# Degrees and gathered sums of the first 384 columns among the last counts; level 1's upper weights on ScalarE; layer norm and own products in other places

## The edit

It loads and stores the last 113 rows of `x` as 112 rows and 1 row. It moves the layer norm's statistics ahead of VectorE's third `hot_pair`, the transposes to between pairs 16 and 20 of TensorE, and the products `ys` and `own0` to earlier pairs. ScalarE takes level 0's upper weights in other places. The degrees and the two gathered sums of columns 0 to 383 stand around TensorE's last pair of units; the degrees now lie in `g_ps` banks, are copied to `cnt_f` by ScalarE, and VectorE scales from the bank. For level 1, ScalarE takes the upper weights in place of GpSimd, and GpSimd's iota `iota_key` follows the split. The diagonal of the degrees is taken after the first two `ut_lower`. `w_split` now counts two for level 0.

The diff, cut to its core (moves of single calls among the pairs are partly left out):

```diff
+EVEN = LAST // 16 * 16
...
+        def z0_bank(i):
+            cols, _ = part(i)
+            return (bank[2], bank[3], bank[0], bank[1])[i][:, 0:cols.stop - cols.start]
+
+        def cnt_bank(h):
+            (a, b) = HALVES[h]
+            return g_ps[h][:, 0:b - a]
...
-            sp.dma_start(x_sb[0:LAST, NT - 1, :], x[(NT - 1) * P:NODES, :]).then_inc(x_in, 16)
+            sp.dma_start(x_sb[0:EVEN, NT - 1, :], x[(NT - 1) * P:(NT - 1) * P + EVEN, :]).then_inc(x_in, 16)
+            sp.dma_start(x_sb[EVEN:LAST, NT - 1, :], x[(NT - 1) * P + EVEN:NODES, :]).then_inc(x_in, 16)
...
             pool.wait_ge(a_added, 2 * NT)
+            pool.wait_ge(w_in[1], 32)
+            pool.tensor_tensor(w_stage[:, 0, :, :], w_stage[:, 0, :, :], w_stage[:, 1, :, :], ALU.subtract)\
+                .then_inc(w1_diffed, 1)
+            for i, n_hi in ((0, 1), (1, 3), (2, 3)):
+                pool.wait_ge(w1_hi_done, n_hi)
+                if i == 1:
+                    pool.wait_ge(w1_diffed, 1)
+                last = pool.tensor_tensor(w_lo[:, 1, :, i * D:(i + 1) * D], w_stage[:, (1, 0, 2)[i], :, :],
+                                          w_hi[:, 1, :, i * D:(i + 1) * D].bitcast(f32), ALU.subtract)
+            last.then_inc(w_split, 1)
             pool.iota(iota_key.rearrange("p (n w) i -> p n w i", n=NT),
...
-            split_weights(1)
             split_weights(2)
...
# ScalarE
-            write_chunks(0, 0, 8)
-            key_table(2)
...
+            starts = chunk_starts(0)
+            write_pair(0, 0, starts[0:2])
+            write_pair(0, 2, starts[2:4])
+            act.wait_ge(var_ready, 1)
+            act.activation(std[:], var_eps[:], ACT.Sqrt).then_inc(std_ready, 1)
+            write_pair(0, 4, starts[4:6])
+            key_table(2)
+            write_pair(0, 6, starts[6:8])
+            act.wait_ge(edge_col_done, 3)
+            act.copy(edge_key[:].rearrange("p (q j) -> p q j", j=EH), edge_cols(1)).then_inc(edge_key_done, 1)
+            act.wait_ge(w_in[0], 32)
+            w_upper(0)
...
+            act.wait_ge(w_in[1], 32)
+            w1_upper(0)
+            w1_upper(2)
...
+            act.wait_ge(cnt_done, 1)
+            for h in (1, 0):
+                if h == 0:
+                    act.wait_ge(own0_scaled, 2)
+                act.copy(cnt_f[:, slice(*HALVES[h])], cnt_bank(h)).then_inc(cnt_read, 1)
+            act.wait_ge(w1_diffed, 1)
+            w1_upper(1)
# VectorE
             hot_pair(1)
-            chain(dve.tensor_reduce(span[:, 1:2], dst_nat[:], AX.XY, ALU.max))
...
-            hot_pair(2)
-            hot_pair(3)
-
-            dve.wait_ge(x_in, 32)
+            dve.wait_ge(x_in, 48)
             for t in range(NT):
                 last = dve.bn_stats(stats[:, t, :], x_sb[:, t, :])
...
             dve.wait_ge(cnt_done, 1)
-            dve.tensor_copy(cnt_f[:], cnt_ps[:, 0:NPAD]).then_inc(cnt_read, 1)
-            dve.wait_ge(cnt_read, 1)
...
-                dve.tensor_tensor(z0[:, c, cols], z0[:, c, cols], cnt_f[:, cols], ALU.mult).then_inc(own0_scaled, 1)
+                if i == 2:
+                    dve.wait_ge(cnt_read, 1)
+                dve.tensor_tensor(z0[:, c, cols], z0[:, c, cols],
+                                  cnt_bank(Z_OUT[i][0])[:, 0:cols.stop - cols.start], ALU.mult).then_inc(own0_scaled, 1)
...
-            add_gathered(0)
+            for i in range(4):
+                add_gathered(i)
+            ut_lower(0, 0)
+            ut_lower(0, 1)
+            dve.wait_ge(cnt_read, 2)
             mark(dve.tensor_tensor(diag[:], cnt_f[:].rearrange("p (t m) -> p t m", t=NT),
                                    ident[:].unsqueeze(1).broadcast_to((P, NT, P)), ALU.mult))
-            add_gathered(1)
-            ut_lower(0, 0)
-            ut_lower(0, 1)
-            add_gathered(2)
+            ut_lower(0, 2)
+            ut_lower(0, 3)
...
# TensorE
+            sum_pair(16)
+            xn_transposes(0)
+            xn_transposes(1)
+            sum_pair(18)
+            xn_transposes(2)
+            xn_transposes(3)
+            sum_pair(20)
             pe.wait_ge(w_split, 1)
             pe.wait_ge(ht_ready, 4)
             ys_product(0, 0)
+            sum_pair(22)
+            ys_product(0, 1)
+            sum_pair(24)
+            ys_product(0, 2)
+            sum_pair(26)
+            own0_product(0)
             sum_pair(28)
...
             pe.wait_ge(own0_ready, 2)
             own0_product(3)
...
+            pe.wait_ge(own0_ready, 3)
+            for _ in degrees(0, ones_sq[:], a_hi):
+                pass
+            pe.wait_ge(ys_ready, NT)
+            gathered_sum(z0_bank(0), 0, [ys_hi, ys_lo], a_hi, True)
+            sum_pair(38)
+            gathered_sum(z0_bank(1), 1, [ys_hi, ys_lo], a_hi, True)
...
+                for u, last in enumerate(degrees(1, ones_sq[:], a_hi)):
+                    if u == 0:
+                        last.then_inc(z_done, 2)
+                last.then_inc(cnt_done, 1)
...
                 if l == 0:
+                    pe.wait_ge(w_split, 2)
                     pe.wait_ge(u_zeroed, 2)
-                    pe.wait_ge(own0_ready, 4)
+                    pe.wait_ge(cnt_read, 2)
+                    pe.wait_ge(own0_scaled, 4)
                     for t in range(NT):
                         last = g_product(0, t, ht_hi, ht_lo, True)
```

More of the change, by code:

```diff
@@ L287, in build @@
         w_hi_done = sem("w_hi_done")
+        w1_diffed = sem("w1_diffed")
+        w1_hi_done = sem("w1_hi_done")
         hot_made = sem("hot_made")
@@ L489, in _ @@
             for l in range(1, LEVELS + 1):
-                sp.wait_ge(w_split, l)
+                sp.wait_ge(w_split, l + 1)
                 load_weights(l)
@@ L504, in _ @@
                 .then_inc(x1_stored, 16)
-            sp.dma_start(out[(NT - 1) * P:NODES, :], x1_sb[0:LAST, NT - 1, :]).then_inc(x1_stored, 16)
+            sp.dma_start(out[(NT - 1) * P:(NT - 1) * P + EVEN, :], x1_sb[0:EVEN, NT - 1, :]).then_inc(x1_stored, 16)
+            sp.dma_start(out[(NT - 1) * P + EVEN:NODES, :], x1_sb[EVEN:LAST, NT - 1, :]).then_inc(x1_stored, 16)
             sp.dma_start(out[SPARE:, :], x1_sb[:, 0, :]).then_inc(x1_stored, 16)
@@ L645, in _ @@
                 gather(s, row_of[:, s:s + 1])
-            pool.wait_ge(x1_stored, 48)
+            pool.wait_ge(x1_stored, 64)
             for s in range(FIXED):
@@ L762, in ys_upper @@
                 act.copy(ys_hi[:, t, :], ys_bank(l, t)).then_inc(ys_hi_done, 1)
-            write_chunks(1, 8, 16)
-            act.wait_ge(rstd_ready, 1)
[L766 to L770, removed]
+            starts = chunk_starts(0)
[10 more added lines that the diff above has]
+            w_upper(0)
+            starts = chunk_starts(8)
+            for j in range(4):
+                write_pair(1, 8 + 2 * j, starts[2 * j:2 * j + 2])
+            starts = chunk_starts(16)
+            write_pair(1, 16, starts[0:2])
+            act.wait_ge(rstd_ready, 1)
+            for t in range(NT):
+                xn_row(t)
+                if t == 1:
+                    write_pair(1, 18, starts[2:4])
+                if t == 3:
+                    write_pair(1, 20, starts[4:6])
             key_table(3)
             act.wait_ge(w_diffed, 1)
+            w_upper(1)
+            write_pair(1, 22, starts[6:8])
             starts = chunk_starts(24)
[L774 to L777, removed]
+            write_pair(2, 24, starts[0:2])
+            ht_upper(0)
+            write_pair(2, 26, starts[2:4])
+            ht_upper(1)
+            w_upper(2)
+            write_pair(2, 28, starts[4:6])
+            ht_upper(2)
+            write_pair(2, 30, starts[6:8])
+            ht_upper(3)
             key_table(4)
[L779 to L782, removed]
             def write_units(g, u):
@@ L792, in write_rest @@
                     write_pair(g, chunks_before(u) + 2 * j, starts[2 * j:2 * j + 2])
+            rest = write_units(2, 20)
+            ys_upper(0, 0)
+            write_rest(2, 22, rest)
+            ys_upper(0, 1)
+            act.wait_ge(b0_in, 16)
             rest = write_units(3, 24)
+            ys_upper(0, 2)
             write_rest(3, 26, rest)
-            ys_upper(0, 0)
+            own0_out(0)
             rest = write_units(3, 28)
-            act.wait_ge(b0_in, 16)
-            ys_upper(0, 1)
-            own0_out(0)
+            ys_upper(0, 3)
             write_rest(3, 30, rest)
-            ys_upper(0, 2)
+            own0_out(1)
             rest = write_units(4, 32)
-            own0_out(1)
-            ys_upper(0, 3)
+            ys_upper(0, 4)
             write_rest(4, 34, rest)
@@ L808, in _, with w1_upper @@
             rest = write_units(4, 36)
-            ys_upper(0, 4)
+            own0_out(3)
             write_rest(4, 38, rest)
-            own0_out(3)
+            def w1_upper(i):
+                act.copy(w_hi[:, 1, :, i * D:(i + 1) * D], w_stage[:, (1, 0, 2)[i], :, :]).then_inc(w1_hi_done, 1)
+            act.wait_ge(w_in[1], 32)
```

(101 more changed lines are left out.)

11 lines of the change are left out of this document (removed).

## What the kernel has to compute

```python
def _edge_conv(x, src, dst, W, b):
    xi = x[dst]
    xj = x[src]
    m = jnp.concatenate([xi, xj - xi], axis=-1) @ W + b
    s = jax.ops.segment_sum(m, dst, num_segments=N)
    cnt = jax.ops.segment_sum(jnp.ones((dst.shape[0],), m.dtype), dst, num_segments=N)
    return s / jnp.maximum(cnt, 1.0)[:, None]
...
    for W, b in ((W0, b0), (W1, b1), (W2, b2)):
        h = jax.nn.relu(_edge_conv(h, src, dst, W, b))
        xs.append(h)
    cat = jnp.concatenate(xs, axis=-1)
    return cat @ Wf + bf
...
x = x + _L0_gnn_ref(_layernorm(x, axis=-1), edge_index, ...)
x = x + _L0_ffn_ref(_layernorm(x, axis=-1)[None], ...)[0]   # top 2 of 8 experts
```

## Where the time went without the edit

| | |
|---|---|
| median of 3 executions | 176.64 us (175.98 to 177.07) |
| profiled execution: its time / its span | 177.76 us / 175.9 us |
| busy share of the span, TensorE (PE) | 82% |
| VectorE (DVE) / ScalarE (ACT) / GpSimd (POOL) | 52% / 36% / 41% |
| chain that ended last, by engine | PE 58%, DVE 16%, DMA 11%, issue 5%, POOL 3% |

### One profiled run, no edit

One profiled execution on the slowest core, in us unless ns is written; L12 is line 12 of the kernel. 1 busy time (PEld: TensorE's weight loads), 2 busy tenths in 40 slices (PEclk: granted clock), 3 DMA queues, 4 the chain that ended last, 5 costly groups with the idle time before them and its releaser, 6 DMA issues.

```text
span 175.9 us, 3014 instructions
## 1 busy us (share of the span) xinstructions
PE 144.8 (82%) x958; PEld 121.4 (69%) x959; DVE 92.2 (52%) x245; ACT 63.9 (36%) x182; POOL 72.2 (41%) x95
## 2 busy tenths in 40 slices
PE   1443394999998899999999698989999999999710
PEld 1332273998798899999999686856666666766600
DVE  6699789768799891344139781622222222223100
ACT  8333975467212140312122640323433333343200
POOL 6605430000499049960001100075555666663661
PEclk9999997599999999999999958999999999999995
DMA  4679999996000699300000450024243333332332
GB/s 147 201 165 368 371 365 267 172 384 229 9 4 0 201 317 347 102 6 0 0 0 4 157 192 6 0 63 89 37 77 66 63 60 60 60 60 34 60 60 30
DMA packets 16983, 21.24 MB, mean 121 GB/s; under 512 B 1794, under 2 KB 13316, under 8 KB 16836
## 3 DMA queue, kind: packets, MB, share of 16 engines
q1 hardware_dynamic: 13764, 16.79, 29.4%
q0 software_dynamic: 3200, 4.20, 14.6%
HBM read 17.72 MB, written 3.26 MB: 119 GB/s over the span
## 4 chain that ended last, share of the span: by engine, by line
PE 58%; DVE 16%; DMA 11%; issue 5%; POOL 3%; ACT 2%; POOLq 1%; SPq 1%; ACTq 0%; DVEq 0%
PE cnt_ps L1648 9%; PE bank L1629 6%; DMA x_sb<-in_x 5%; PE bank L1505 4%; PE g_ps L1629 4%; PE cnt_ps L1642 3%; PE cnt_ps L1505 3%; PE bank L1622 3%; PE g_ps L1340 2%; PE g_ps L1341 2%; PE g_ps L1342 2%; DMA out_rows<-y_sb,row_of 2%; DVE a_hi L1038 2%; DMA out_rows<-y_sb,row_put 2%; DVE hot_lo L955 2%
## 5 line engine op out<-in xcount | busy, mean ns | idle before, releaser
L1648 PE MATMUL cnt_ps<-w_sb,h_t 128*128 x104 | 24.7, 380 | 1.2 <-ACT h_t L870 1.2
L1648 PEld LDWEIGHTS cnt_ps<-w_sb,h_t 128*128 128x128 f32 x104 | 18.8, 190 | 3.9 <-issue 1.9
L640 POOL DMA_INDIRECT out_rows<-y_sb,row_of x10 | 15.9, 1591 | 12.7 <-DMA out_rows<-y_sb,row_of 10.1
L634 POOL DMA_INDIRECT xg<-x_rows,row_of x12 | 12.0, 997 | 20.7 <-DVE row_of L1309 17.4
L1396 PE MATMUL bank<-hot_key,hot_lo 125*128 125x45 bf16 (+4 forms) x80 | 8.3, 244 | 11.2 <-DVE hot_key L958 7.2
L955 DVE TENSOR_TENSOR hot_lo<-iota_lo,edge_rel 125x1024 bf16<-125x1024 int16 x20 | 13.8, 690 | 3.0 <-PE g_ps L1396 2.9
L1396 PEld LDWEIGHTS bank<-hot_key,hot_lo 125*128 125x128 bf16 x80 | 5.2, 123 | 13.6 <-DVE hot_key L958 11.7
L1278 DVE TENSOR_TENSOR y_sb<-cnt_ps,b_bc 128x256 f32<-128x256 f32 x13 | 5.5, 425 | 17.3 <-PE cnt_ps L1648 17.3
L1629 PE MATMUL bank<-w_sb,xt 128*128 x28 | 13.4, 600 | 0.7 <-ACT xt L874 0.5
L1274 DVE TENSOR_TENSOR h_pre<-bank,b_bc 128x512 f32<-128x512 f32 x7 | 4.8, 692 | 16.0 <-PE bank L1629 16.0
L866 ACT ACTIVATE h_act<-h_pre 128x512 f32<-128x512 f32 x13 | 8.2, 629 | 9.7 <-DVE h_pre L1274 9.7
(11 more groups left out here) (289 smaller groups left out, 407.4 us busy)
## 6 DMA issues: line engine op xcount, KB each, us to landing
w_sb<-in_L_ffn_W SPq DMA_DIRECT2D x16, 512.0 KB, 9.6
b_bc<-in_L_ffn_b SPq DMA_DIRECT2D x8, 256.0 KB, 4.9
w_stage<-in_L_gnn_W SPq DMA_DIRECT2D x3, 512.0 KB, 5.7
w_stage<-in_L_gnn_Wf SPq DMA_DIRECT2D x4, 256.0 KB, 7.6
b_bc<-in_L_ffn_b SPq DMA_DIRECT2D x1, 1024.0 KB, 9.1
x_sb<-in_L_gnn_bf POOLq DMA_DIRECT2D x1, 640.0 KB, 14.3
x_rows<-x_f SPq DMA_DIRECT2D x1, 640.0 KB, 3.3
x_sb<-in_x SPq DMA_DIRECT2D x1, 512.0 KB
```

The lines of the kernel that those rows point to most:

```text
L634: pool.indirect_dma_start(out=xg[:, b, :], out_offset=None, in_=x2_rows, in_offset=bass.IndirectOffsetOnAxis(ap=rows, axis=0)).then_inc(x_ ...
L640: pool.indirect_dma_start(out=out, out_offset=bass.IndirectOffsetOnAxis(ap=rows, axis=0), in_=y_sb[:, b, :], in_offset=None, compute_op=AL ...
L1648: last = pe.matmul(bank[3][:, 0:D], h_t[:, k, :], w2_sb[:, ds(e, 1), k, :], start=k == 0, stop=k == HC - 1)
```

## Timing with the edit

The edit saved 1.4% of the run time.

The changed kernel took 174.55 us (median of 4, 174.11 to 176.45) against 176.69 us for the kernel before; the ratio of the two is 0.9861, with a 95% interval of 0.9815 to 0.9907. Executed ten times more beside other kernels it gave a ratio of 0.9874 (0.9829 to 0.9919). So it is faster by 1.3 to 1.4%, some 2.1 to 2.5 us, where 5.4 us had been forecast. The ratios leave out the executions that fell in a slower state of the chip.

What follows compares the result with a forecast made beforehand. VectorE was taken to bound the count matrix until 30 us, TensorE from there; 176.6 - 1.5 (counts sooner) - 4.0 (counts to level 1) = 171.1 us. Predicted 171.2 us, range 168.0 to 174.8.

Steps and rivals of the forecast that it cites:

- should be complete 2 to 5 us sooner, were nothing added: Count matrix, up to 44.6 us: earlier norm lets transposes and products fill TensorE's idle 10 us; net of added sums, 1.5 us.
- The second term: Between counts and level 1: sums and wide degrees leave, GpSimd sheds 4.1 us; 6 to 7 us instead of 10.7, gain 4.
- half of them: From 30 to 36 us, where TensorE bounds the counts: half of its busy time at a granted clock of 0.53.
- the landing of the last 113 rows of x holds back the layer norm, worth 2 us: Start of the kernel: these rows take 8.90 us to land, holding the norm until 11.01 us; splitting one row gains 2 us.
- the sums put ahead of the last pair delay the counts by 2.6 us: Ahead of the counts' end: a gathered sum (about 1.7 us) and degrees of 384 columns (about 0.9) add about 2.6 us.
- The way to slower: Pair chain: ScalarE's wait for level 0's weights stalls it while the clock falls, 179 us; slower by over 1% 0.04.
- all behind level 1's start shifts along: From level 1's start to the end: everything moves with that start, and the weight waits keep their distance.

## Review

### Why the prediction was wrong

The direction was right and so was the range, but the gain was less than half of the forecast: 2.1 us of 5.4.

**The main cause, with its number.** The whole gain, and more, comes from the tail, the work around and behind the last counts. With only the tail changed and the old front kept, the kernel took 0.9813 of the time before; with the whole change it took 0.986 to 0.987; with only the front changed 1.0024; with neither, 0.9958 (all four have the split of the last 113 rows of x). The front (layer norm, transposes, products and weights in other places, up to the last pair of one-hot products) costs 1.2 us with the old tail, and had been counted as a gain of 4.1 us: 1.5 us net of the 2.6 us of sums that only change place.

**Step: the matrix of counts "should be complete 2 to 5 us sooner, were nothing added".** This is the step that failed. With the added sums moved behind the last pair, the last pane (the product of the last pair of one-hot units, which ScalarE copies out) was copied at 44.87 us, against 44.56 us in the kernel before: 0.3 us later, not 2 to 5 us sooner. The sum had taken 4.1 us for it, so it was off by 4.4 us, more than the whole miss (3.4 us). The second term gave some 1.2 us back: from the last pane to level 1 it was 13.25 us and is 8.07 us, 5.2 us less where 4.0 had been taken. That the time still fell inside the range is owed to this surplus and not to the reasoning on the counts. As traced, with the sums ahead of the last pair, the last pane was copied at 48.31 and 47.43 us (two traces of the changed kernel), 3.8 and 2.9 us later and not 1.5 us sooner. The argument had been that TensorE was idle for 10 us ahead of 30 us and that earlier products would fill these. They did not: between 11 and 30 us it was busy 9.72 us instead of 9.08. The reading from the waits, not tested move by move, is that this idle time was not free for use: each pair of units of one-hot codes goes from VectorE to TensorE to ScalarE and back over a few buffers, and everything placed earlier stands in front of a pair on one of the three. The traces show what did:
- The statistics ahead of the third pair hold TensorE for 2.4 us up to 11.4 us. That wait is moved and not new: in the old place, behind the fourth pair, they held it for 2.9 us up to 14.4 us.
- ScalarE stands at the first normalized row until 20.3 us and holds the panes; TensorE waits 3.1 us and VectorE 2.9 us. In the kernel before, the longest such waits around 19 us were 1.8 and 0.8 us.
- Later VectorE waits 1.2 and 1.1 us for ScalarE's upper parts of weights and of the transposed rows, ahead of the next one-hot pair.

By 28.1 us TensorE had done the units 0 to 19 of 40, where the kernel before had done 0 to 25 at 30.1 us. The products began 1.8 us sooner (28.90 for 30.73 us), and three more pairs were left to do among them. The prediction had also read the granted clock of 0.53 between 30 and 36 us as "half of them": it is the mean of the stretch, nearly all of which ran at the lower level, up to 35.7 us.

**Step: the landing of the last 113 rows of x holds back the layer norm, worth 2 us.** Wrong for the old order. The chain of waits named the transfer because it came last, but VectorE had ended its fourth pair at 10.88 us, 0.15 us before. With only these rows split into 112 and 1 the kernel took 0.9958 of the time, 0.7 us less, and the statistics began 0.35 us sooner. A wait that ends last by 0.15 us is worth little until something else moves. In the new order, with the statistics ahead of the third pair, they did begin at 8.35 us instead of 11.03. But the norm did not come 2 us sooner: the first normalized row started at 20.30 us instead of 17.75, 2.5 us later.

**What made the norm late in the new place.** GpSimd's six operations on 5 columns, which had taken 3.1 us with their gaps (14.61 to 17.71 us), took 7.8 us (12.48 to 20.27 us), as one of them lasted 5.79 us while VectorE ran without a pause. This was not foreseen, but it is only a part: with these operations on VectorE the kernel took 0.9815 of the time before instead of 0.9874, about 1 us and not clear of noise, and the pair behind the transposes came 1.07 us sooner. The first normalized row then started at 19.22 us, still 1.5 us later than in the kernel before, although its scale and shift were ready at 13.14 us: on ScalarE it stands behind the copies of a pane of units 16 and 17.

**Step: the second term, 4 us between the counts and level 1.** Right as it was put, and a little small: from the first product behind the degrees to level 1 it is 5.95 us (50.43 to 56.38), where it had been 10.69 us (47.12 to 57.81); 6 to 7 us had been said. But 2.6 us of it is TensorE's work moved to the other side of the last pair, and the sum took that into account. What is new is mainly the idle time that it closes, and the traces put that at 1.3 us (old front) to 1.8 us (new front) in the stretch from the pair of units 36 and 37 to level 1; 0.3 to 0.5 us less of TensorE's busy time comes on top. In time, the kernels with only the tail exchanged differ by 1.45 to 1.50%, 2.6 to 2.7 us.

**Step: the sums put ahead of the last pair delay the counts by 2.6 us.** As a term of the counts' end it was right, as a price it is none: with these sums moved behind the pair, the counts end 2.56 us sooner and level 1 starts only 0.26 us sooner. TensorE is busy from the pair of units 36 and 37 to level 1 in either order. A sum over its busy and idle time, rather than over the ends of the counts, would have shown both this and the bound of the second term.

**The way to slower** (ScalarE waiting for level 0's weights, the clock falling under the added sums) did not occur: ScalarE's wait ahead of its first weight copy (14.12 us) is not in the trace, and under the added sums the granted clock is 1.00.

**Step: "all behind level 1's start shifts along".** True of the two traces first compared (118.1 us from there to the end in both), not of all. With the new tail the clock fall near 100 us stayed away in two of five traces, and from level 1's start to the end it took 116.3 and 116.4 us; in the three traces with the old tail it took 117.6 to 118.1 us. That difference of up to 1.8 us is in no term of the prediction.

**Open:** the new tail's gain in the times (2.6 us with the old front, 2.7 with the new) is larger than the 1.60 and 2.34 us by which the stretch ahead of level 1 shrank in the traces. The clock fall that stays away in some executions is the likely rest: an estimate from the numbers above is 15 of 28 executions times 1.5 us, some 0.8 us. That was not tested. Nor was it tried which of the front's moves costs most, or which part of the tail (the order of the sums, ScalarE's weights, VectorE's order, GpSimd's iota) closes the idle time; in the kernel before it was VectorE's last lower part that came last ahead of level 1, GpSimd's weights having ended at 57.25 us, 0.56 us before.

### What to carry to other kernels

Idle time of an engine inside a loop over three engines is not free space for that reason alone: here the work moved ahead brought the counts 0.3 us later instead of 2 to 5 us sooner. Before counting on it, follow one turn through all the engines and ask what each new instruction stands in front of. For an engine that is busy from some point up to the next stage, sum its work and its gaps up to there: reordering is worth only the gaps that it closes. And when a chain of waits names a transfer, look at how long the engine behind it had been free; here it was 0.15 us of 8.9. Last, hold the traces against each other behind the edited stretch too: here 1.5 us of a difference lay 45 us behind it, in the clock.

### What the runs showed of the hardware

**GpSimd stood for 5.79 us beside VectorE.** From 13.28 to 19.01 us VectorE ran twelve tensor operations with both inputs in SBUF and no gap; GpSimd's two-input operation on 128 x 5 elements began at 13.28 and ended at 19.07 us, 0.06 us behind the first pause. It took 5.79 us in each of the four traces, of three different kernels, that have this order with the small operations on GpSimd. The Trainium skill, in "SBUF — State Buffer", section "Who interferes with whom", says that VectorE operations with two SBUF inputs and GpSimd operations that read SBUF exclude each other, the one that issues first keeping the ports for the whole instruction. The four traces fit an exclusion in that the wait ends with VectorE's first pause; that it lasted over twelve instructions in a row goes beyond what the page says. Nor is it a rule: in the kernel before, VectorE ran nine such operations without a gap from 14.55 to 19.11 us, and GpSimd's same six small operations went through in that time, 0.20 to 0.68 us each:

```profile
14.55 0.68 DVE L955 TENSOR_TENSOR hot_lo<-iota_lo,edge_rel 125x1024 bf16<-125x1024 int16 x1
...
15.37 0.20 POOL L558 TENSOR_TENSOR newton<-newton,var_eps 128x5 f32<-128x5 f32 x1
...
16.54 0.52 POOL L561 TENSOR_TENSOR shift<-mv,rstd 128x5 f32<-128x5 f32 x1
```

What made the difference is open; in the long case the two engines' operations began in the same 0.01 us. Larger operations vary too: GpSimd's three lower parts of level 1's weights took 4.92 us beside the old tail and 4.13 us beside the new, for a reason that no run separates.

**A transfer of 113 rows.** 113 rows of 1 KB took 8.90 us to land. The Trainium skill, in "DMA: Bandwidth & Descriptors", says under "How many engines (k)" that a transfer is spread over the largest number of engines, up to 16, that divides its outer size. 113 is prime, 112 is 7 x 16. The split kernel fits that: in the changed kernel the first statistics start at 8.35 us without a wait, and the DMA moved 210 GB/s between 6 and 11 us for 191 before. The landing itself is not in its trace.

**The clock, at about 30 us.** With about the same work in front, TensorE's products began at the slow pace in six of the eight traces (one of 256 columns every 0.21 us, later every 0.12), up to 35.7 us in the kernel before and up to 33.5 us in the first trace of the changed one, but in the second trace of the same changed kernel they ran at the fast pace from 29.1 us on. This alone moves level 1 by about 0.9 us (56.38 and 55.50 us). The first trace of the changed kernel records the granted clock as 1.00 (2.4 GHz) in this stretch although the pace is the slow one; in the kernel before the record says 0.50 (1.2 GHz). So the pace of equal matmuls was the better witness here than the clock's record.

**The clock, at about 100 us.** In all eight traces TensorE is idle there for about 1.4 us, works for about 1 us and is idle again for 0.3 to 1 us. In six of them the granted clock fell to 0.50 (1.2 GHz), and 20 products of 128 columns took 3.08 to 4.49 us; in two it stayed at 1.00 (2.4 GHz), and they took 2.47 us. The two are kernels with the new tail, and the same tail showed the fall in three other traces.
